# Expert weights cast in 512 pieces of 2048 elements, and one-hot rows scaled by ScalarE, in an attention and mixture-of-experts layer

### What does this kernel compute?

```python
xn = layernorm(x)
# attention over channels: softmax(q^T k) per head, 16 heads of 64
attn = merge(softmax(q.T @ k / sqrt(d)) @ v.T) @ Wo.T
# 16 experts, 4 of them per token, and 2 shared experts
topk_idx, tw = route(xn)                       # 4 experts and weights per token
h = einsum('td,edf->etf', xn, gate_w)          # gate_w, up_w, down_w: 16 x 1024 x 1024
u = einsum('td,edf->etf', xn, up_w)
y = einsum('etf,efd->etd', silu(h) * u, down_w)
routed = einsum('etd,te->td', y, combine)
shared = (silu(xn @ sh_gate) * (xn @ sh_up)) @ sh_down
out = x + attn + routed + shared
```

### What does the change do?

The source and the target of a cast are seen as 512 rows of 2048 elements instead of 128 rows of 8192, by the new helper `quarters`; the bytes and the order of the 48 casts stay. `one_hot_tokens` goes from GpSimd to ScalarE, as two activations with a scale, behind the second Silu of each pair. GpSimd issues all 48 casts in a row.

```diff
+        def quarters(w, e):
+
+            return w[e * P:(e + 1) * P, :].rearrange("p (q c) -> (p q) c", c=2 * D)
+
...
                 def cast(n):
                     e, i = divmod(n, 3)
-                    g.dma_start(wb_d[i][e * P:(e + 1) * P, :], (gatew, upw, downw)[i][e * P:(e + 1) * P, :]).then_inc(s_cast, 16)
-
-                def one_hot_tokens(t):
-                    om = ohm[t % 2].rearrange("p (k m) -> p k m", k=TOPK)
-                    mv4 = mov[t % 2].rearrange("p (k v m) -> p k v m", k=TOPK, v=2)
-                    g.wait_ge(s_oh, t + 1)
-                    if t >= 2:
-                        g.wait_ge(s_tab, t - 1)
-                    g.tensor_scalar(mv4[:, :, 0, :], om, pnum1, None, ALU.mult)
-                    g.tensor_scalar(mv4[:, :, 1, :], om, float(t), None, ALU.mult)
-                    g.drain().then_inc(s_mov, 1)
-
-                for n in range(8):
-                    cast(n)
-                g.wait_ge(s_const, 48)
-                for t in range(NT):
-                    one_hot_tokens(t)
-                    cast(8 + t)
-                for n in range(8 + NT, 3 * NEXP):
+                    g.dma_start(quarters(wb_d[i], e), quarters((gatew, upw, downw)[i], e)).then_inc(s_cast, 16)
+
+                for n in range(3 * NEXP):
                     cast(n)
...
+                def one_hot_tokens(t):
+
+                    om = ohm[t % 2].rearrange("p (k m) -> p k m", k=TOPK)
+                    mv4 = mov[t % 2].rearrange("p (k v m) -> p k v m", k=TOPK, v=2)
+                    a.wait_ge(s_oh, t + 1)
+                    if t >= 2:
+                        a.wait_ge(s_tab, t - 1)
+                    a.activation(mv4[:, :, 0, :], om, AF.Identity, bias=f32(0.0), scale=pnum1)
+                    a.activation(mv4[:, :, 1, :], om, AF.Identity, bias=f32(0.0), scale=float(t)).then_inc(s_mov, 1)
+
                 def shared_silu(u):
...
+                        if ft % 2 == 1 and 0 <= slot_of(u, ft) < NT:
+                            one_hot_tokens(slot_of(u, ft))
```

### What did one profiled run look like?

How to read it: one execution, slowest core, us unless ns; L and a number is a source line. 1 busy time by engine, 2 the same in 40 slices (tenths; PEclk the granted TensorE clock), 3 DMA queues, 4 the chain that set the end, 5 groups by cost and what they waited for, 6 DMA issues and landing times.

```text
span 3274.5 us, 48855 instructions; the slowest of 8 cores (3213.1 to 3274.5 us)
## 1 busy us (share of the span) xinstructions
PE 2756.2 (84%) x18776; PEld 1788.2 (55%) x18950; DVE 784.7 (24%) x1676; ACT 617.4 (19%) x1142; POOL 803.5 (25%) x680
## 2 busy tenths in 40 slices
PE   2588759585858488299999999999999999999997
PEld 1343324232323243046777777767767777777775
DVE  2444102121111111012222222222222222222222
ACT  2532000000000000012222222222222222222221
POOL 0000000222121220003333343334333333343331
PEclk7899879897979799699999999999999999999999
DMA  8869972898989899955565554554574647445743
GB/s 189 258 154 149 120 127 71 116 148 115 141 122 130 133 136 124 124 220 140 148 149 144 153 137 92 143 149 77 145 223 73 150 75 220 79 73 79 219 74 59
DMA packets 100480, 440.25 MB, mean 134 GB/s; under 512 B 39952, under 2 KB 40208, under 8 KB 86928
## 3 DMA queue, kind: packets, MB, share of 16 engines
q0 software_dynamic: 74944, 360.60, 60.0%
q1 hardware_dynamic: 25312, 76.52, 7.5%
HBM read 825.77 MB, written 217.84 MB: 319 GB/s over the span
## 4 chain that ended last, share of the span: by engine, by line
PE 71%; issue 10%; another core or an unknown queue 7%; POOLq 3%; DMA 3%; DVE 1%; POOL 1%; ACT 1%; SPq 1%; DVEq 0%; ACTq 0%
PE pheap L616 33%; PE pheap L635 16%; PE pheap L571 9%; PE pheap L553 7%; POOLq L332 3%; DMA heap<-x 3%; PE pheap L598 2%; POOL heap L331 1%; PE pheap L423 1%; PE pheap L487 1%; PE pheap L528 1%; SPq L260 0%; ACT heap L646 0%; ACT heap L725 0%
## 5 line engine op out<-in xcount | busy, mean ns | idle before, releaser
L616 PE MATMUL pheap<-heap 128*128 128x256 bf16 x10112 | 1129.2, 274 | 35.1 <-DVE heap L842 31.2
L616 PEld LDWEIGHTS pheap<-heap 128*128 128x128 bf16 x10112 | 990.6, 98 | 177.4 <-issue 42.5
L635 PE MATMUL pheap<-heap 128*128 128x512 bf16 x2449 | 541.5, 379 | 4.2
L553 PE MATMUL pheap<-heap 128*128 128x512 bf16 x2003 | 480.6, 400 | 69.8 <-DVE heap L804 66.8
L842 DVE TENSOR_TENSOR heap<-pheap,heap 128x256 bf16<-128x256 f32 x632 | 267.7, 425 | 893.3 <-ACT heap L725 868.7
L366 POOL DMA_INDIRECT out<-heap x158 | 252.3, 1597 | 640.8 <-DMA out<-heap 500.8
L725 ACT ACTIVATE heap<-pheap 128x256 bf16<-128x256 f32 x632 | 241.9, 384 | 884.9 <-PE pheap L616 843.6
L571 PE MATMUL pheap<-heap 128*128 128x512 bf16 x1506 | 346.3, 391 | 73.9 <-DVE heap L821 71.8
L635 PEld LDWEIGHTS pheap<-heap 128*128 128x128 bf16 x2528 | 244.0, 98 | 279.7
L553 PEld LDWEIGHTS pheap<-heap 128*128 128x128 bf16 x2048 | 210.4, 103 | 334.0 <-issue 115.3
L571 PEld LDWEIGHTS pheap<-heap 128*128 128x128 bf16 x1536 | 154.1, 100 | 265.4 <-issue 93.9
(11 more groups left out here) (133 smaller groups left out, 1105.0 us busy)
## 6 DMA issues: line engine op xcount, KB each, us to landing
heap<-x SPq DMA_DIRECT2D x64, 512.0 KB, 10.2
gate_d<-gatew POOLq DMA_DIRECT2D x16, 2048.0 KB, 22.6
up_d<-upw POOLq DMA_DIRECT2D x16, 2048.0 KB, 22.2
down_d<-downw POOLq DMA_DIRECT2D x16, 2048.0 KB, 22.0
out<-heap SPq DMA_DIRECT2D x32, 512.0 KB, 14.0
xn_d<-heap SPq DMA_DIRECT2D x33, 256.0 KB, 5.7
xt_d<-heap SPq DMA_DIRECT2D x8, 1024.0 KB, 8.4
heap<-xt_d SPq DMA_DIRECT2D x8, 1024.0 KB, 17.5
```

The lines of the kernel that those rows point to most:

```text
L553: mm = t.matmul(bank(b + i), wsh[h][i][:, c * FF + ft * P:c * FF + (ft + 1) * P], xs[sp % 2][:, c * 512:(c + 1) * 512], start=(c == 0), st ...
L616: mm = t.matmul(bank(ft % 2, MT, MT * i), ww[:, c * FF + ft * P:c * FF + (ft + 1) * P], xT[j % 2][:, c * MT:(c + 1) * MT], start=(c == 0), ...
L635: mm = t.matmul(bank(b + half), gp[j % 2][:, f * MT + a * P:f * MT + (a + 1) * P], wd[:, f * D + half * 512:f * D + half * 512 + 512], sta ...
```

### How fast was the old version?

| what | value |
|---|---|
| median of 3 runs | 3318.76 us (3294.72, 3318.76, 3601.13) |
| profiled execution | 3276.06 us, span of the slowest core 3274.5 us |
| TensorE matmul busy | 2756.2 us (84% of the span) |
| VectorE, ScalarE, GpSimd busy | 784.7, 617.4, 803.5 us |
| DMA queue of GpSimd (q0) | 74944 packets, 360.60 MB, 60.0% of 16 engines' span |
| one cast, issue to landing (median) | 22.0 to 22.6 us |
| ScalarE Silu of 128x512 (L706) | 597 ns each |

### Faster or slower?

Run time went up by 5.6%.

The changed kernel is slower: against runs of the kernel before on the same chip (median 3306.74 us) the ratio is 1.0565, 95% interval 1.0421 to 1.0709. The profiled execution took 3479.1 us, its slowest core 3477.5 us, where it was 3274.5 us. (The median of all four runs, 3687.86 us, contains runs in which one die was disturbed; the ratio leaves them out.)

A forecast was written before the change was run, and what follows sets the result against it. The prediction took the casts and the shared stage to bound the experts' start: 1310 instead of 1490 us, with 1784 us behind it unchanged. 3276 less 180 is 3096 us, 3120 us for timed runs; range 3040 to 3245 us.

The forecast's parts named there:

- in pieces a quarter as long I expect those waits to shrink: Shared stage: waits for loads of x beside casts shrink but do not vanish; stage ends between 1250 and 1340 us.
- TensorE's wait for GpSimd: Shared-expert stage: TensorE loses 195.4 us in 23 waits for GpSimd's scaled one-hot rows; the change takes this away.
- The casts' pace: GpSimd's casts: all issued from 272 us on, 48 times 20.1 us is 965 us, through near 1240 instead of 1395 us.
- The price I feared for four times as many pieces: Casts: 512 pieces cost more than 128, 27 us a cast, last near 1570 us, about 3410 us; slower had chance 0.06.
- ScalarE's part: Scaling of one-hot rows on ScalarE: 64 passes of 632 elements, about 0.75 us each, under 50 us.
- the forecast's 180 us: Start of the experts, after the last cast: 1310 us instead of 1490 us, 180 us less.
- the pace of the last nine casts: End of the shared stage, kernel before: nine casts queued together at 1214 us, through at 1395 us, 20.1 us each.

### Why was the prediction wrong?

I forecast 3120 us, faster than before; measured was a ratio of 1.0565, 3479.1 us in the profiled execution. The main cause: with all 48 casts queued at once the DMA engines always have a cast to serve. They serve GpSimd's and SyncE's queue packet by packet in turn (3232 packets from either in 800 us), and a cast's packet, 26.1 KB in the mean, takes 3.72 us where one of x (4.0 KB) takes 0.23 us. A load of x of 512 KB then lands after 108.8 us, VectorE waits 706.6 us for x, TensorE 404.4 us for VectorE, and the shared stage ends 188.8 us later than before.

- **The step that failed: "in pieces a quarter as long I expect those waits to shrink", so that the shared stage would end between 1250 and 1340 us.** It ended at 1679 us, and the waits for x grew from 202.3 to 706.6 us. I took the new layout for shorter pieces. The rows of one cast lie one behind the other in memory on both sides, so 512 rows of 2048 are the same block as 128 rows of 8192, and it was cut into the same packets: 74944 on GpSimd's queue before and after. With the old layout put back alone the ratio was 1.0543, the same loss. With each cast split by columns into four transfers, whose rows do not touch, packets fell to 3.6 KB in the mean, x landed in 20.4 us, and the kernel took 3203.11 us, 0.9666 of the time before. What the prediction expected of short pieces does happen; the change did not make them.
- **What the Trainium skill says of the turns.** The Trainium skill (DMA: Bandwidth & Descriptors, "Queues, rings and completion order") says that an engine takes its queues round-robin, a whole packet at a time. The trace agrees: 3232 packets from either queue in 800 us while both had work. The page's 9 to 17 descriptors in a packet can't be seen in these records, where the packets that alternate are single rows of x and pieces of 32768 bytes of a cast.
- **TensorE's wait for GpSimd was read as a pure loss of 195.4 us.** It was also a brake: GpSimd's drain behind each scaling ended only 0.4 to 2.0 us after the last packet of the cast ahead of it (31 of 32 times), so casts went out one by one, some 19 us apart, and SyncE's queue got two packets for each of GpSimd's. With the scaling on ScalarE and the casts back at their old places, the casts went out 7.4 us apart, VectorE waited 587.8 us for x and TensorE 273.2 us for VectorE's additions of it, and the kernel took 3380.8 us (one execution) beside 3300.33 us. So taking the wait away turned it into a longer one. A row stood in the profile before that shows the danger: two waits for x of over 50 us each where nine casts were queued together (and three more, 94.8 us, where the first eight were). I priced it at the end of the stage and did not carry it to all of it.
- **The casts' pace was right for this kernel.** 48 casts took from 274 to about 1257 us, 20.5 us each, where I had put 20.1 us and 1240 us. The price I feared for four times as many pieces did not come, as there were no more pieces. The earlier end of the casts was worth nothing, because the experts had to wait for the shared stage.
- **ScalarE's part was right.** Its busy time rose from 617.4 to 663.4 us, 46 us where I had said under 50, and between 250 and 1750 us no wait of TensorE for ScalarE stands in the list.
- **How far the idea could go.** With one cast in flight at a time and the rest as changed, the kernel took 3206.67 us (one execution), much as with casts split by columns. In both, the shared stage had no wait for x, and TensorE then waited once for 271 and 256 us, for the last cast and the first gathers. So even a gain of the forecast's kind ended at 3.3%, short of the forecast's 180 us: once x gets its share the casts end at 1331 to 1348 us, and not at the 1240 us that I had put by the pace of the last nine casts, which held x up.

### What carries over to other kernels?

Before a wait between two streams is taken out, ask what it holds back: a stream of bulk transfers that is released all at once can starve a small one that the critical engine waits for, even if the bytes of the small one are few. Count packets and bytes of each queue in a stretch where both are busy; equal numbers of packets of unequal length tell how the engines are shared. And a new shape of a contiguous block is no new transfer: look at the packets, not at the access pattern, and if pieces must be short, make them lie apart, or keep one long transfer in flight.

### What did the runs show of the hardware that was not expected?

- Rows of an in-memory cast that touch were joined: packets of 32768 bytes from rows of 4 KB and of 16 KB alike (26.1 KB in the mean, with the packets of 4 bytes among them). Rows that lay apart stayed single (4096 bytes, 3.6 KB in the mean).
- Short packets cost the casts little: between 400 and 1200 us they took 142 us of an engine for each MB (83.5% of 16 engines for 75.04 MB), as the long ones of the changed kernel did (94.0% for 84.41 MB). In short packets the casts were through at 1347.7 us, one by one in long packets at 1330.7 us, where the changed kernel had them through at about 1257 us; but in both runs SyncE's queue moved nearly three times the bytes of the changed kernel between 400 and 1200 us (36.47 and 36.57 MB to 12.79 MB).
- A drain on GpSimd lasted as long as the cast that GpSimd had issued ahead of it: in the kernel before, 31 of 32 ended 0.4 to 2.0 us after the cast's last packet, and the one with no cast in flight took 5.3 us instead of 18.2 us in the median.
- Equal turns are very unequal shares: 94.0% of the DMA engines' time for the casts, 5.8% for x and all else on SyncE's queue.
